# Weights loaded from two queues in half blocks, and two weight blocks turned between the transposes of x

**Profiler page.** One profiled execution on the slowest core, in us unless ns is written; L12 is line 12 of the kernel. 1 busy time (PEld: TensorE's weight loads), 2 busy tenths in 40 slices (PEclk: granted clock), 3 DMA queues, 4 the chain that ended last, 5 costly groups with the idle time before them and its releaser, 6 DMA issues.

```text
span 128.2 us, 2657 instructions; the slowest of 8 cores (127.2 to 128.2 us)
## 1 busy us (share of the span) xinstructions
PE 120.9 (94%) x909; PEld 114.1 (89%) x909; DVE 94.2 (73%) x317; ACT 88.9 (69%) x236; POOL 49.4 (39%) x84
## 2 busy tenths in 40 slices
PE   6999799999999999999999999999999999999950
PEld 6876599988889999999999989999899999999940
DVE  0768267586896989586887899899774687964993
ACT  4047345777697899889895885865958865798510
POOL 6400000080233646465646475515600275249200
PEclk9999999999999999999999999999999999999999
DMA  3899996091000000000000000000000000001001
GB/s 87 163 228 281 311 310 179 2 314 22 5 5 0 0 0 5 0 0 0 0 5 3 0 0 3 0 5 3 0 0 0 5 0 0 0 0 43 5 0 41
DMA packets 7773, 6.49 MB, mean 51 GB/s; under 512 B 560, under 2 KB 6736, under 8 KB 7760
## 3 DMA queue, kind: packets, MB, share of 16 engines
q1 hardware_dynamic: 7616, 6.26, 18.5%
q10 hardware_dynamic: 144, 0.07, 0.2%
HBM read 6.06 MB, written 0.26 MB: 49 GB/s over the span
## 4 chain that ended last, share of the span: by engine, by line
PE 79%; DMA 9%; DVE 6%; ACT 2%; SPq 1%; issue 1%; POOL 1%; DVEq 0%
PE bank L525 14%; PE bank L527 14%; PE bank L526 13%; PE bank L805 10%; DMA vp_mid<-in_w_qkv 9%; PE bank L642 6%; PE bank L611 6%; PE bank L854 4%; PE bank L838 3%; PE bank L658 2%; PE bank L599 1%; PE bank L621 1%; DVE work L1301 1%; DVE late L1474 1%; PE bank L748 1%
## 5 line engine op out<-in xcount | busy, mean ns | idle before, releaser
L987 ACT ACTIVATE work<-work,neg_max 128x512 f32<-128x512 f32 (+3 forms) x32 | 17.7, 555 | 8.3 <-DVE neg_max L1301 8.3
L438 POOL TENSOR_SCALAR work<-work,row_inv 128x512 f32<-128x512 f32 (+3 forms) x32 | 17.0, 536 | 16.8 <-DVE row_inv L1309 16.8
L1061 ACT ACTIVATE vu<-bank,b 128x256 f32<-128x256 f32 x32 | 14.1, 476 | 4.4 <-PE bank L527 4.4
L805 PE MATMUL bank<-w,vu 128*128 128x128 f32 x116 | 16.4, 276 | 0.0
L1301 DVE CUSTOM_DVE_ANT_0 work<-bank,work 128x512 f32<-128x512 f32 (+3 forms) x32 | 14.9, 481 | 1.8 <-POOL work L429 1.5
L805 PEld LDWEIGHTS bank<-w,vu 128*128 128x128 f32 x116 | 14.7, 191 | 0.2
L1474 DVE SCALAR_TENSOR_TENSOR late<-bank,qu_t,late 128x128 f32<-128x128 f32 x40 | 11.5, 344 | 3.2 <-PE bank L805 3.1
L1245 DVE TENSOR_TENSOR p_lo<-bank,p_hi 128x384 fp32r<-128x384 f32 (+2 forms) x26 | 12.2, 491 | 1.1 <-ACT p_hi L999 1.0
L642 PE MATMUL bank<-ident,work 128*128 128x128 f32 x80 | 11.9, 275 | 0.1
L999 ACT ACTIVATE p_hi<-bank 128x384 fp32r<-128x384 f32 (+2 forms) x26 | 10.8, 455 | 0.5 <-PE bank L642 0.3
L423 POOL TENSOR_TENSOR rstd<-var_eps,half_power 128x2 f32<-128x2 f32 x7 | 4.9, 704 | 15.8 <-DVE var_eps L1219 15.6
(11 more groups left out here) (177 smaller groups left out, 373.2 us busy)
## 6 DMA issues: line engine op xcount, KB each, us to landing
work<-in_w_qkv SPq DMA_DIRECT2D x2, 512.0 KB, 7.4
w<-in_w_qkv SPq DMA_DIRECT2D x2, 512.0 KB, 12.8
late<-in_eW SPq DMA_DIRECT2D x1, 960.0 KB
w<-in_eW SPq DMA_DIRECT2D x1, 960.0 KB
vp_mid<-in_w_qkv SPq DMA_DIRECT2D x1, 512.0 KB, 11.1
vp_last<-in_w_qkv SPq DMA_DIRECT2D x1, 512.0 KB, 11.8
late<-in_w_out SPq DMA_DIRECT2D x1, 512.0 KB, 13.4
x_in<-in_x SPq DMA_DIRECT2D x1, 256.0 KB, 3.1
```

The costliest lines, as they stand in the source:

```text
L438: g.tensor_scalar(probs(u, c), probs(u, c), row_inv[:, c:c + 1], 1.0, ALU.mult, ALU.mult).then_inc(s["row_normed"], 1)
L805: last = mm(YE_BANK[k % len(YE_BANK)][:, tile(t)], hidden[:, e, tile(t)], w2[:, e, :], start=True, stop=True)
L987: a(probs(u, c), probs(u, c), ACT.Exp, bias=neg_max[:, c:c + 1], scale=-1.0, accum_out=row_sum[:, c:c + 1]).then_inc(s["row_exped"], 1)
L1061: a(hidden[:, e, 0:w], HID_BANK[k % len(HID_BANK)][:, 0:w], ACT.Relu, bias=b1[:, e:e + 1]).then_inc(s["hid_ready"], 1)
```

**Timings so far.**

| | before |
|---|---|
| median time, 3 runs | 129.75 us |
| profiled execution: its time | 129.96 us |
| its span, slowest core (all cores 127.2 to 128.2) | 128.2 us |
| granted TensorE clock, by core | 0.989 to 1.000 |
| PE busy | 120.9 us (94%) |
| DVE busy | 94.2 us (73%) |
| ACT busy | 88.9 us (69%) |
| chain that ended last | PE 79%, DMA 9%, DVE 6%, ACT 2% |
| bytes from memory | 6.06 MB read |

**Computes.**

```python
x = x + layernorm(attention(layernorm(x)))
x = x + layernorm(moe(layernorm(x)))

# attention, per head
qu, ku, vu, q, k, v = split(x @ w_qkv)          # block order in w_qkv
la = where(causal, 0, sigmoid(qu * scale @ ku.T))
su = la @ vu                                     # per block of 128 keys
p  = softmax(q * scale @ k.T - silu(su))         # causal
o  = (p @ v) joined over heads @ w_out

# moe: 15 experts of 128 x 128 x 128, the top 3 by softmax gates, and a shared one
h  = relu(x @ eW1 + eb1);  ye = h @ eW2 + eb2
out = shared + sum of ye * gate over the chosen experts
```

**Patch.**

`w_qkv` blocks qu, ku and vu load in halves of 512 columns. SyncE issues qu left, vu left, vu right, qu right, k; ScalarE issues ku left, ku right, q, v on its own queue once six constants are made. `turn_weights(0)` and `(1)`, now the left halves of ku and qu, stand between the two transposes of x. The order of the turns, products, values and projections and the PSUM banks change, and the copies of ScalarE and VectorE follow. The instructions that compute are the same ones. The diff, with context cut:

```diff
         w2_flat = w2[:, :, :].rearrange("p e n -> p (e n)")
-        w_raw = dict(ku=work[:, 5 * 1024:6 * 1024], vu=work[:, 6 * 1024:7 * 1024], qu=vp_whole[MID_TILE][:, :],
+        w_raw = dict(vu=work[:, 5 * 1024:6 * 1024], qu=work[:, 6 * 1024:7 * 1024], ku=vp_whole[MID_TILE][:, :],
                      q=vp_whole[LAST_TILE][:, :], k=w2_flat[:, 0:1024], v=w2_flat[:, 1024:2048])
...
         N_VALUES = 16
-        VALUE_BANK = [0, 2, 3, 6, 1, 0, 3, 0, 7, 0, 4, 5, 1, 7, 6, 0]
+        VALUE_BANK = [0, 2, 3, 0, 2, 0, 2, 1, 7, 0, 4, 5, 1, 7, 6, 0]
         VALUES_V = [1, 3, 5, 7] + list(range(8, 15))
...
             cwt_made cwt_moved bias_made bias_moved hid_made hid_ready ye_made ye_added ye_weighed shared_added shared_joined ffn_normed ffn_centred result_ready tile_ready last_ye last_root last_rstd eps_made""".split()
-        s = {n: ctx.enter_context(nc.semaphore(n)) for n in names + ["w_vu_right"] + ["w_" + n for n in QKVS]}
+        s = {n: ctx.enter_context(nc.semaphore(n)) for n in names + ["w_qu_right", "w_ku_right", "w_vu_right"] + ["w_" + n for n in QKVS]}
...
         ov = out.rearrange("(t p) d -> p t d", p=P)
-        order = ["ku", "qu", "q", "k", "v"]
-        products = [("mu", 1, 0), ("mq", 2, 3), ("wv", 4, None)]
-        PRODUCT_BANK = [2, 3, 0, 1, 6, 7]
+        order = ["qu", "ku", "q", "k", "v"]
+        products = [("mu", 0, 1), ("mq", 2, 3), ("wv", 4, None)]
+        TURNS = [(1, 0), (0, 0), (1, 1), (0, 1), (2, 0), (2, 1), (3, 0), (3, 1), (4, 0), (4, 1)]
+        HALVED = ["qu", "ku", "vu"]
+        SP_LOADS = [("qu", 0), ("vu", 0), ("vu", 1), ("qu", 1), ("k", None)]
+        ACT_LOADS = [("ku", 0), ("ku", 1), ("q", None), ("v", None)]
...
+        def load_place(n, half):
...
+            at, size = (half * 512, 512) if n in HALVED else (0, 1024)
+            return w_raw[n][:, at:at + size], w_qkv[:, QKVS[n] * 1024 + at:QKVS[n] * 1024 + at + size]
...
+        def loaded(n, half):
+            return s["w_" + n + ("_right" if half and n in HALVED else "")]
...
+        def turn_moved(n):
...
+            half = TURNS[n][1]
+            return ("wt_moved_v" if half else "wt_moved_a"), sum(h == half for _, h in TURNS[:n + 1])
+        PRODUCT_BANK = [1, 3, 3, 0, 6, 7]
         prod_dst = dict(mu=(mu_hi, mu_lo), mq=(mq_hi, mq_lo), wv=(wv_hi, wv_lo))
...
             sp.dma_start(x_in[:, :, :], xv).then_inc(s["x_loaded"], 16)
-            pair = work[:, 5 * 1024:7 * 1024].rearrange("p (m n) -> p m n", m=2)
-            pair_in = w_qkv[:, QKVS["ku"] * 1024:(QKVS["vu"] + 1) * 1024].rearrange("p (m n) -> p m n", m=2)
-            sp.dma_start(pair[:, :, columns(0)], pair_in[:, :, columns(0)]).then_inc(s["w_vu"], 16)
-            sp.dma_start(pair[:, :, columns(1)], pair_in[:, :, columns(1)]).then_inc(s["w_vu_right"], 16)
-            for n in order[1:]:
-                sp.dma_start(w_raw[n], w_qkv[:, QKVS[n] * 1024:(QKVS[n] + 1) * 1024]).then_inc(s["w_" + n], 16)
+            for n, half in SP_LOADS:
+                home, source = load_place(n, half)
+                sp.dma_start(home, source).then_inc(loaded(n, half), 16)
             sp.dma_start(wo_raw[:, :, :], w_out.rearrange("(h p) n -> p h n", p=P)).then_inc(s["wo_loaded"], 16)
...
                     wait_values(before[-1])
+                if k == 7:
...
+                    pe.wait_ge(s["prod_lo"], 1)
                 if k == 8:
...
-                m, half = k // 2, k % 2
...
-                pe.wait_ge(s["w_" + order[m] if m else "w_vu_right" if half else "w_vu"], 16)
+                m, half = TURNS[k]
...
+                pe.wait_ge(loaded(order[m], half), 16)
                 if k >= 4:
...
-                    pe.wait_ge(s["wt_moved_a" if k % 2 == 0 else "wt_moved_v"], (k - 4) // 2 + 1)
-                elif 4 + k in VALUE_BANK[:8]:
-                    wait_values(VALUE_BANK.index(4 + k))
+                    moved, count = turn_moved(k - 4)
...
+                    pe.wait_ge(s[moved], count)
                 if bank[4 + k % 4] is XT_BANK[1]:
...
-                pe.wait_ge(s["wt_moved_v" if half else "wt_moved_a"], (left if right is None else max(left, right)) + 1)
+                for m in (left,) if right is None else (left, right):
+                    moved, count = turn_moved(TURNS.index((m, half)))
+                    pe.wait_ge(s[moved], count)
                 if right is None:
                     pe.wait_ge(s["wo_loaded"], 16)
-                if k < 4:
-                    wait_values(max(n for n in range(8) if VALUE_BANK[n] == PRODUCT_BANK[k]))
+                if k == 0:
+                    pe.wait_ge(s["xt_moved"], 1)
+                elif k == 1:
+                    wait_values(2)
+                elif k == 2:
...
+                    pe.wait_ge(s["prod_lo"], 2)
+                elif k == 3:
+                    wait_values(5)
                 for n in range(4):
...
                 last.then_inc(s["xt_made"], 1)
+                if n == 0:
+                    turn_weights(0)
+                    turn_weights(1)
             warm(KEEP_WARM[2])
-            turn_weights(0)
-            for k in range(4):
+            for k in range(3):
                 value_high(k)
-            value_rest(0)
-            value_rest(1)
-            turn_weights(1)
-            value_rest(2)
-            value_rest(3)
+            for k in range(3):
+                value_rest(k)
+            value_group(3)
+            turn_weights(2)
+            multiply_weights(0)
+            turn_weights(3)
             value_group(4)
-            turn_weights(2)
-            turn_weights(3)
             value_group(5)
+            turn_weights(4)
+            multiply_weights(1)
+            turn_weights(5)
             value_group(6)
             value_group(7)
-            turn_weights(4)
-            turn_weights(5)
-            multiply_weights(0)
             turn_weights(6)
-            multiply_weights(1)
             turn_weights(7)
...
+            pe.wait_ge(s["prod_lo"], 2)
+            wait_values(6)
+            project_u(0)
             multiply_weights(2)
+            turn_weights(8)
             multiply_weights(3)
-            turn_weights(8)
             turn_weights(9)
...
-            pe.wait_ge(s["prod_lo"], 2)
-            project_u(0)
             multiply_weights(4)
...
+            pe.wait_ge(s["prod_lo"], 4)
+            wait_values(7)
+            project_q(0)
             multiply_weights(5)
...
-            pe.wait_ge(s["prod_lo"], 4)
-            project_q(0)
...
                 act.wait_ge(s["wt_made"], k + 1)
-                a(w_t[:, k // 2, 0:512], bank[4 + k % 4][:, :], ACT.Copy).then_inc(s["wt_moved_a"], 1)
+                a(w_t[:, TURNS[k][0], 0:512], bank[4 + k % 4][:, :], ACT.Copy).then_inc(s["wt_moved_a"], 1)
...
+            act.wait_ge(s["consts_made"], 6)
+            for n, half in ACT_LOADS:
+                home, source = load_place(n, half)
+                act.dma_start(home, source).then_inc(loaded(n, half), 16)
             turned_high(0)
...
             turned_high(1)
+            move_weights(0)
             turned_whole(0)
+            move_values(0)
+            move_weights(1)
             turned_whole(1)
             value_weights_high(1)
-            move_weights(0)
-            for k in range(0, 6, 2):
-                move_values(k)
-            move_weights(2)
+            move_values(2)
+            product_high(0)
+            move_values(4)
+            move_weights(4)
+            product_high(1)
             move_values(6)
-            move_weights(4)
-            product_high(0)
             move_weights(6)
-            product_high(1)
+            move_u(0)
             product_high(2)
+            move_weights(8)
             product_high(3)
-            move_weights(8)
-            move_u(0)
             product_high(4)
+            q_high(0)
             product_high(5)
-            q_high(0)
             tanh_logits(0)
...
                 dve.wait_ge(s["wt_made"], k + 1)
-                v.tensor_copy(w_t[:, k // 2, 512:1024], bank[4 + k % 4][:, :]).then_inc(s["wt_moved_v"], 1)
+                v.tensor_copy(w_t[:, TURNS[k][0], 512:1024], bank[4 + k % 4][:, :]).then_inc(s["wt_moved_v"], 1)
...
             move_values(1)
-            move_weights(1)
             move_values(3)
+            move_weights(2)
+            product_low(0)
+            move_weights(3)
             move_values(5)
-            move_weights(3)
+            product_low(1)
+            move_weights(5)
             move_values(7)
-            move_weights(5)
-            product_low(0)
             move_weights(7)
-            product_low(1)
             product_low(2)
...
             product_low(4)
+            q_low(0)
             product_low(5)
-            q_low(0)
```

**Predicted.** TensorE was taken to bound the stage. Idle time 1.6 us plus 0.44 for one block ahead, less 0.3 and 0.4, gave 1.3 us, of which 1.1 was kept: 128.65 us, range 128.1 to 129.5.

**Effect.** Slower: a run takes 3.8% more time than it did.

| | before | after |
|---|---|---|
| median time (4 runs each) | 129.83 us | 134.99 us (134.06 to 135.48) |
| ratio | | 1.0376, 95% interval 1.0307 to 1.0445 |
| profiled execution, its time | 129.96 us | 134.06 us |
| its spans by core | 127.2 to 128.2 us | 130.1 to 132.3 us |
| clock of the slowest core, mean | 1.000 | 0.987 |

The change was to gain 1.1 us and costs about 5 us. The cores, which lay within 1.0 us before, now lie 2.2 us apart. The profiled execution is the shortest of the four, so its trace accounts for 4.1 of the 5.2 us; in the other three the slowest core had a lower mean clock (0.966 to 0.967) and a span of 133.1 to 133.8 us. The slowest core of the profiled execution is core 3; these are the chain's steps on it in order of time (start us, us, what), from its start to the first values.

What follows compares the result with a forecast made beforehand.

Steps and rivals of the forecast that it cites:

- The step that failed: Start of the values: unchanged near 8.5 us, though 768 KB instead of 512 KB are asked for ahead.
- The rival that was named: Before the values: ku's left half lands near 9.5 us, values start near 10.5, about 130.3 us; chance of slower 0.09.
- the forecast gain: Whole stage, reaching the kernel's end: 1.3 us by the sum, 1.1 us kept for waits not seen.
- 1.6 us of idle time: TensorE, first value matmuls to first lookahead logits: 17.90 us holding 16.3 us of work, so about 1.6 us idle.
- one turned block less behind the start of the values, 0.44 us: Between the transposes of x: one block more than before lies ahead of the values, gaining 0.44 us.
- 0.7 us as idle: Idle time that stays in the stage: 0.3 us at the seams and 0.4 us at value group 8.
- The 0.4 us that the prediction set down for value group 8 waiting on product 5: Value group 8 waits for product 5, now behind the projection of q: 0.4 us stays idle.
- the same 16.3 us of work: Values to lookahead logits: eight value groups, two projections, nine transpose blocks and six weight products, 16.3 us.
- where 0.3 was set down: Seams of TensorE's work in this stage: 0.3 us of idle time stays.

**Why the prediction was wrong.**

The prediction had the time at 128.65 us, 1.1 us faster; it is 134.99 against 129.83 us, slower by 3.8% (3.1 to 4.5%).

**The step that failed: "I take the start of the values as unchanged, near 8.5 us."** It set 768 KB against the 512 KB that stood ahead of the values before and held that the second queue and the 205 GB/s moved from 6 to 8 us leave room for it. But the load engines were busy for 92% of that stretch, and nothing in the sum stood for the loads asked for beside and behind the early halves. The trace shows the first values at 12.98 us on the slowest core instead of 8.47. The main cause of the loss is the new arrangement of the loads: vu's left half, on which all values wait, is copied at 8.84 to 10.85 us by ScalarE, where it was 7.07 to 7.96 before, and ku's left half, which was part of the same early load, starts its transposes at 8.07 to 9.79 us. The kernel before with nothing but these loads changed took 134.47 us, a ratio of 1.034 where the change has 1.038; with the same half blocks asked for on one queue in the order of before, it took 130.55 us, a ratio of 1.002.

**Why the loads come late.** Loads under way at the same time share the load engines, so that a load isn't finished when the bytes ahead of it have been moved. On the slowest core 1.9 MB had been moved by 10 us, when the left halves of ku and vu were at last complete: more than x and all of qu, ku and vu (1.84 MB), although ku's right half landed near 10.5 us and another half past 12. By 9.7 us, just before ku's left half landed, ScalarE's queue had moved 0.76 MB, at least 0.24 MB of it for q and v, which were asked for behind ku and weren't needed yet. Before, about 1.13 MB had been moved by 8 us, 2 x (226 + 136 + 205) KB, when the pair of left halves was complete, with x 0.79 MB. The two stretches that, with one from 6 to 8 us at 205 GB/s, make up that sum, on the slowest core of the kernel before:

```profile
2.00:4.00 2.00, 2.00 (x11) 2.00 (x11) 0.03 (x1) 0.08 (x1) 1.04 (x4) 1.00 1.07 226
4.00:6.00 2.00, 2.00 (x13) 1.88 (x11) 1.92 (x12) 0.00 (x0) 0.94 (x2) 1.00 0.68 136
```

The Trainium skill says on its page "DMA: Bandwidth & Descriptors" that the queues of SyncE and ScalarE are rings on the same 16 engines, which take packets from them in turn (section "Queues, rings and completion order"), and that issuing from several engines saves only issue time (section "Rules for kernel authors"). The trace agrees as far as it goes: ScalarE's queue moved 1.64 MB in the changed kernel, and neither ku's nor vu's left half came sooner for it.

The parts of the arrangement, each taken off in a kernel of its own on the TensorE order of before:

| loads | ratio | interval |
|---|---|---|
| two queues, qu left ahead of vu left | 1.034 | 1.030 to 1.038 |
| two queues, vu left ahead | 1.027 | 1.018 to 1.037 |
| one queue, vu, ku and qu left, then the right halves | 1.018 | 1.010 to 1.026 |
| one queue, qu behind both halves of vu and ku | 1.002 | 1.000 to 1.004 |

The last step is clear of noise: asking for qu's left half ahead of the right halves of ku and vu costs 1.6%. The first two steps (0.7% and 0.9%) have the expected sign, but their intervals overlap, so the price of the second queue alone and that of qu ahead of vu alone stay open. The change with all its loads on one queue took 134.69 us, no clear gain: four cores ended at 128.5 to 128.9 us, two at 132.2 and 132.4. Which core is slowest varies from execution to execution, and it sets the time.

**What was not in the prediction: the clock.** On five of the eight cores the granted clock fell after TensorE's wait, to a mean of 0.50 to 0.60 from 10 to 12 us, where 0.50 is 1.2 of 2.4 GHz; on the other three it stayed at 1.00. On the slowest core TensorE stood idle for 3.19 us, and the stretch from 10 to 12 us ran at 0.50; from ku's first transpose to the first values it took 3.19 us there, and 1.74 us on a core whose clock stayed at 1.00 (core 4; its two lines follow). With 13 warm-up matmuls in the place of the wait, the clock stayed at 1.00, and the kernel took 132.95 us, a ratio of 1.021 instead of 1.038: about 2.1 us of the loss go with the clock, and 2.7 us are left with the clock whole. The Trainium skill describes this on the page "TensorE: Matmul & The Clock Gate" (section "HAM oscillation — how this bites in real kernels"): a wait for a load lets the clock drop, and the work behind it starts at half rate. This trace agrees on five cores, at 0.50.

```profile
9.02 0.66 PE L854 MATMUL bank<-ident,vp_mid 128*128 128x128 f32 x4 [2.15 <-DMA vp_mid<-in_w_qkv]
...
10.76 1.00 PE L577 MATMUL bank<-wu_hi,xn_hi 128*128 128x512 f32 x3
```

**The rival that was named had the right mechanism and too small a price.** It said that ku's left half lands near 9.5 us, that TensorE, in order, can't turn the second half of x until then, that the values start near 10.5 us and the time is 130.3 us. ku's left half was turned at 9.79 us. The values started 2.5 us later than the rival had it: 0.3 us from the landing, 0.7 us because the two turned blocks, the warm-ups and x between the landing and the values take 1.74 us at full clock and it allowed 1.0, and 1.45 us (3.19 less 1.74) for the clock. Its 130.3 us also kept most of the forecast gain, 2 us later being only 0.55 us slower, and that gain didn't come. It was given too little chance, 0.09 for slower. And the place of the two turned blocks isn't needed for the loss: the kernel before, without them there, lost 3.4% by the loads alone. With them moved behind the first value groups the changed kernel took 136.07 us, but there a value copy stood behind a turned block's copy on ScalarE and TensorE waited about 1.0 us for it, so what their place costs by itself stays open.

**The gain from the TensorE order.** The prediction counted on 1.6 us of idle time from the first values to the first lookahead logits, and on one turned block less behind the start of the values, 0.44 us; of that it left 0.7 us as idle. The gain didn't come. From the first values to value group 8, the slowest cores took 18.39 us after and 18.77 before, and a core with the clock at 1.00 took 18.38 us after and 18.24 before, although a turned block fewer lies in that stretch after the change. The 0.4 us that the prediction set down for value group 8 waiting on product 5 was nearly right: 0.52 us. The 1.6 us of idle time was that of one core; on the core just named the same 16.3 us of work took 17.37 us before, so 1.1 us were idle. To the first lookahead logits that core then gained 0.57 us (17.37 to 16.80), since 0.9 us of idle time stayed over 15.9 us of work where 0.3 was set down, and the wait for product 5 took the rest away (from the logits to value group 8 it is 1.58 us after and 0.87 before). With the changed kernel's loads all on one queue, four cores had the first turned blocks by 7.0 us, and they took 18.33 to 18.59 us from the first values to value group 8, no less than before (18.24 to 18.77); the one of them that waited for no load in between took 18.33 us, and 18.26 before. The TensorE order of the change with the loads exactly as before wasn't run.

**What held:** a difference in this stage reaches the end in full. Group 8 started 4.13 us later and the span is 4.1 us longer.

**What to carry to other kernels.**

When many loads are under way, the first one needed may be complete only when much of the rest is too: here 1.9 MB had been moved when the first 256 KB that TensorE waited for were there. What stands ahead of it delays it (1.6% here for one half block), and what is asked for beside it may. So ask for what the first work needs, in the order of need, even if something wanted later seems to fill a gap. Holding the later loads back would follow from it, but wasn't tried here. Before a block is turned "in idle time", look at when it lands on every core, since TensorE waits in order, and here its clock fell to half on five cores of eight; 13 matmuls of zeros in that wait gave 2.1 us back.

**What the runs showed of the hardware.**

- The wait before a fall of the clock wasn't the same for all cores. In the changed kernel core 4 idled 2.15 us and stayed at 1.00, core 5 idled 1.50 us and ran the stretch from 10 to 12 us at 0.50. From ku's first transpose to the first values it is 1.74 us on core 4 and 2.66 us on core 5.
- The rate of a core's loads had a hole from 4 to 6 us: 90 to 177 GB/s on the cores of the changed kernel and 127 to 196 before, against 202 to 275 and 213 to 268 from 2 to 4 us. What makes it wasn't tried.
- ScalarE's table load, 1.28 us, moved with the waits around it: at 0.80 us before, at 3.56 to 6.11 us behind the loads that ScalarE issues, and at 6.57 to 7.25 us when a wait without loads stood there, where on every core the copy of x came right behind it.
